# Unit scores of a slot: six units by query tile instead of by pair of heads

## The diff under test

Before, units 0 to 2 held the first pair of heads and units 3 to 5 the second: query tile 3 of both heads (512 keys each), then query tiles 2 and 0 (384 and 128 keys, two maxima), then query tile 1 (256 keys). After, units 0 to 3 hold query tiles 3 and 2 of the first pair and of the second, unit 4 holds query tile 1 of all four heads, and unit 5 query tile 0 of all four. Each unit has one maximum. The mask tile becomes four blocks wide, for unit 5.

```diff
--- before.py
+++ after.py
@@ -133,7 +133,7 @@
 
         ident = sb("ident", [P, P])
         identb = sb("identb", [P, P], BF16)
-        maskneg = sb("maskneg", [P, 2, P], BF16)
+        maskneg = sb("maskneg", [P, G, P], BF16)
         before = sb("before", [P, P], BF16)
         onesb = sb("onesb", [P, P], BF16)
         iota_i = sb("iota_i", [P, 64], I32)
@@ -561,7 +561,7 @@
             pool.affine_select(out=ident[:, :], in_=ident[:, :], compare_op=ALU.not_equal, fill=1.0, base=0,
                                pattern=[[-1, P]], channel_multiplier=1).then_inc(s_pc, 1)
             pool.affine_select(out=maskneg[:, :, :], in_=maskneg[:, :, :], compare_op=ALU.is_ge, fill=MASKED, base=0,
-                               pattern=[[0, 2], [-1, P]], channel_multiplier=1).then_inc(s_pc, 1)
+                               pattern=[[0, G], [-1, P]], channel_multiplier=1).then_inc(s_pc, 1)
             pool.affine_select(out=before[:, :], in_=before[:, :], compare_op=ALU.is_ge, fill=0.0, base=-1,
                                pattern=[[1, P]], channel_multiplier=-1).then_inc(s_pc, 1)
             pool.affine_select(out=upto[:, :, :], in_=upto[:, :, :], compare_op=ALU.is_ge, fill=0.0, base=0,
@@ -867,28 +867,28 @@
                         if u == 0:
                             pe.wait_ge(s_st[gu // 2], ST * b + (ahead + 1) * ST)
                         pe.wait_ge(s_red, due(6 * slot + u - 1))
-                        pair, kind = u // 3, u % 3
 
                         def scores(dst, h, qt, start):
-                            pe.matmul(dst, qs[0:MROW, p1, h, qt * P:(qt + 1) * P], ks[0:MROW, p1, h, 0:(qt + 1) * P],
+                            pe.matmul(dst, qs[0:MROW, p1, G * gu + h, qt * P:(qt + 1) * P], ks[0:MROW, p1, G * gu + h, 0:(qt + 1) * P],
                                       start=start, stop=False, skip_group_check=True)
 
                         def mask(dst, m):
                             return pe.matmul(dst, identb[:, :], maskneg[:, 0:m, :], start=False, stop=True, skip_group_check=True)
 
-                        for j in range(2):
-                            h = G * gu + 2 * pair + j
-                            if kind == 0:
-                                scores(pU[:, q, j, :], h, 3, True)
-                                last = mask(pU[:, q, j, 3 * P:4 * P], 1)
-                            elif kind == 1:
-                                scores(pU[:, q, j, 0:3 * P], h, 2, True)
-                                scores(pU[:, q, j, 3 * P:4 * P], h, 0, False)
-                                last = mask(pU[:, q, j, 2 * P:4 * P], 2)
-                            else:
-                                scores(pU[:, q, 0, 2 * j * P:(2 * j + 2) * P], h, 1, j == 0)
-                                if j:
-                                    last = mask(pU[:, q, 0, :].rearrange("p (h b k) -> p h b k", h=2, b=2)[:, :, 1, :], 2)
+                        if u < 4:
+                            pair, qt = u // 2, 3 - u % 2
+                            for j in range(2):
+                                scores(pU[:, q, j, 0:(qt + 1) * P], 2 * pair + j, qt, True)
+                                last = mask(pU[:, q, j, qt * P:(qt + 1) * P], 1)
+                        elif u == 4:
+                            for j in range(2):
+                                for i in range(2):
+                                    scores(pU[:, q, j, 2 * i * P:(2 * i + 2) * P], 2 * j + i, 1, i == 0)
+                                last = mask(pU[:, q, j, :].rearrange("p (h b k) -> p h b k", h=2, b=2)[:, :, 1, :], 2)
+                        else:
+                            for h in range(G):
+                                scores(pU[:, q, 0, h * P:(h + 1) * P], h, 0, h == 0)
+                            last = mask(pU[:, q, 0, :].rearrange("p (h k) -> p h k", h=G), G)
                         last.then_inc(s_u, 1)
                     elif name == "PV":
                         if k == 0 and g == 0:
@@ -1056,15 +1056,13 @@
                         if u == 0:
                             dve.wait_ge(s_spl, due(4 * slot - 4))
                         dve.wait_ge(s_u, 6 * slot + u + 1)
-                        pair, kind = u // 3, u % 3
-                        hs = slice(2 * pair, 2 * pair + 2)
-                        if kind == 0:
-                            last = dve.tensor_reduce(nmax[q][:, hs, 3], pU[:, u % 2, :, :], AX.X, ALU.max, negate=True)
-                        elif kind == 1:
-                            dve.tensor_reduce(nmax[q][:, hs, 2], pU[:, u % 2, :, 0:3 * P], AX.X, ALU.max, negate=True)
-                            last = dve.tensor_reduce(nmax[q][:, hs, 0], pU[:, u % 2, :, 3 * P:4 * P], AX.X, ALU.max, negate=True)
+                        if u < 4:
+                            pair, qt = u // 2, 3 - u % 2
+                            last = dve.tensor_reduce(nmax[q][:, 2 * pair:2 * pair + 2, qt], pU[:, u % 2, :, 0:(qt + 1) * P], AX.X, ALU.max, negate=True)
+                        elif u == 4:
+                            last = dve.tensor_reduce(nmax[q][:, :, 1], pU[:, u % 2, :, :].rearrange("p j (h k) -> p (j h) k", h=2), AX.X, ALU.max, negate=True)
                         else:
-                            last = dve.tensor_reduce(nmax[q][:, hs, 1], pU[:, u % 2, 0, :].rearrange("p (h k) -> p h k", h=2), AX.X, ALU.max, negate=True)
+                            last = dve.tensor_reduce(nmax[q][:, :, 0], pU[:, u % 2, 0, :].rearrange("p (h k) -> p h k", h=G), AX.X, ALU.max, negate=True)
                         last.then_inc(s_red, 1)
                     elif name == "N":
                         slot, gm, q = 4 * b + (g - 1), (g - 1) % 4, pb if g else (pb + 1) % 2
```

## What the kernel has to compute

```python
scores = jnp.einsum('bhqd,bhkd->bhqk', q, k) * (1.0 / np.sqrt(HD))
causal = (jnp.arange(t)[:, None] >= jnp.arange(t)[None, :]).astype(scores.dtype)
scores = scores * causal - (1.0 - causal) * NEG
attn = jax.nn.softmax(scores, axis=-1)
out = jnp.einsum('bhqk,bhkd->bhqd', attn, v)
```

## Baseline

| what | before |
|---|---|
| time, median of 3 runs | 672.2 us (668.4 to 674.61) |
| profiled execution: its time / its span | 668.21 / 666.4 us |
| TensorE matmul busy | 519.3 us (78%) |
| VectorE busy | 448.7 us (67%), 1402 instructions |
| ScalarE busy | 379.7 us (57%) |
| GpSimd busy | 366.1 us (55%) |
| chain that ended last, by engine | PE 41%, issue 15%, DVE 13%, DMA 13%, POOL 11%, ACT 4% |

### Its profile

The page is one execution under the profiler, slowest core; times in us unless marked ns, Lnnn a source line. Parts: engine busy times, 40 slices in busy tenths (PEclk is TensorE's granted clock), DMA queues, the critical chain, the costliest instruction groups (busy, mean ns, idle before and its releaser), DMA issues.

```text
span 666.4 us, 17040 instructions
## 1 busy us (share of the span) xinstructions
PE 519.3 (78%) x4293; PEld 342.8 (51%) x4326; DVE 448.7 (67%) x1402; ACT 379.7 (57%) x915; POOL 366.1 (55%) x577
## 2 busy tenths in 40 slices
PE   2168999998798798898797997511599999999930
PEld 0034445454454354354353552211589999989930
DVE  4357767878679579678577783436267777767726
ACT  4316776876776676777676767420255555555520
POOL 7113444754875875865765848574144545454544
PEclk9999999999999899999899998755599999999985
DMA  2434334243243243343376402732222222222228
GB/s 78 107 98 115 102 106 120 89 117 103 87 127 98 82 125 95 105 118 84 100 219 164 128 3 66 246 133 80 50 56 66 59 60 67 59 60 60 60 90 288
DMA packets 61937, 67.79 MB, mean 102 GB/s; under 512 B 8402, under 2 KB 52245, under 8 KB 59456
## 3 DMA queue, kind: packets, MB, share of 16 engines
q1 hardware_dynamic: 56128, 58.22, 31.5%
q0 software_dynamic: 4608, 8.47, 4.0%
q10 hardware_dynamic: 1152, 0.53, 0.3%
HBM read 44.63 MB, written 21.12 MB: 99 GB/s over the span
## 4 chain that ended last, share of the span: by engine, by line
PE 41%; issue 15%; DVE 13%; DMA 13%; POOL 11%; ACT 4%; SPq 1%; POOLq 1%; DVEq 1%; ACTq 0%
DMA result_rows<-yg,ydest 9%; PE pO L843 8%; PE pU L873 7%; PE pS L859 6%; PE pU L991 4%; PE pS L1001 4%; PE pM L831 3%; PE pU L877 3%; POOL pr L595 3%; POOL routed_rows L642 2%; PE pM L921 2%; POOL rstd L607 2%; ACT yg L789 1%; DMA ks<-k_parts 1%; PE pM L946 1%
## 5 line engine op out<-in xcount | busy, mean ns | idle before, releaser
L699 ACT ACTIVATE pr<-pS 128x512 f32<-128x512 f32 (+1 forms) x352 | 188.3, 559 | 81.1 <-PE pS L859 73.4
L873 PE MATMUL pU<-ks,qs 96*128 96x512 bf16 (+3 forms) x512 | 115.9, 307 | 24.2 <-DMA ks<-k_parts 17.5
L655 POOL DMA_INDIRECT result_rows<-yg,ydest x80 | 79.2, 990 | 96.0 <-ACT yg L789 81.1
L843 PE MATMUL pO<-pr,va 128*9 128x512 f32 (+3 forms) x1024 | 94.6, 442 | 26.2 <-POOL pr L595 21.7
L595 POOL TENSOR_SCALAR_AFFINE_SELECT pr<-pr 128x512 f32<-128x512 f32 x128 | 81.2, 638 | 58.5 <-ACT pr L699 56.6
L1062 DVE TENSOR_REDUCE nmax<-pU 128x2 f32<-128x1024 f32 x64 | 78.4, 1225 | 50.1 <-PE pU L877 48.0
L859 PE MATMUL pS<-qs,ks 128*128 128x256 bf16 (+3 forms) x480 | 107.5, 298 | 5.1 <-ACT pr L699 4.2
L642 POOL DMA_INDIRECT routed_rows<-rows,dest x64 | 65.6, 1025 | 53.6 <-DVE res_row L1180 33.8
L1001 PE MATMUL pS<-qs,xnT 128*128 x640 | 87.2, 280 | 0.2 <-issue 0.2
L873 PEld LDWEIGHTS pU<-ks,qs 96*128 96x128 bf16 x512 | 45.5, 99 | 80.5 <-issue 29.9
L877 PE MATMUL pU<-maskneg,identb 128*128 128x256 bf16 (+1 forms) x320 | 82.1, 257 | 0.0
(11 more groups left out here) (168 smaller groups left out, 852.4 us busy)
## 6 DMA issues: line engine op xcount, KB each, us to landing
ks<-k_parts SPq DMA_DIRECT2D x48, 192.0 KB
qs<-q_parts SPq DMA_DIRECT2D x16, 384.0 KB
xg<-routed_rows SPq DMA_DIRECT2D x80, 65.0 KB, 1.9
w1s<-L_ffn_W SPq DMA_DIRECT2D x4, 1024.0 KB, 6.5
ks<-result_rows SPq DMA_DIRECT2D x8, 512.0 KB, 6.7
q_parts<-parts SPq DMA_DIRECT2D x16, 192.0 KB
k_parts<-parts SPq DMA_DIRECT2D x16, 192.0 KB, 2.7
qs<-q_parts SPq DMA_DIRECT2D x16, 192.0 KB
```

What stands on the lines that cost most here:

```text
L655: pool.indirect_dma_start(results[:, :], bass.IndirectOffsetOnAxis(ap=ydest[q][:, 0:1], axis=0), yg[q % 2][:, :], None, bounds_check=2 * B ...
L699: act.activation(prob_of[kb][:, h:h + nh, :], pS[:, (g + i) % 2, 0:nh * QN[kb]].rearrange("p (h q) -> p h q", h=nh), ACT.Exp, scale=SCALE) ...
L843: last = pe.matmul(pO[32 * h:32 * h + HD + 1, kb * P:T], va[pvp][:, kb, G * gm + h, :], prob_of[kb][:, h, :], start=(kb == 0), stop=(kb == ...
L873: pe.matmul(dst, qs[0:MROW, p1, h, qt * P:(qt + 1) * P], ks[0:MROW, p1, h, 0:(qt + 1) * P], start=start, stop=False, skip_group_check=True)
```

## Measured

Run time went up by 0.59%.

The kernel after took 674.8 us, median of 20 runs (672.67 to 678.48), beside 671.86 us for the kernel before, median of 20 runs (667.25 to 676.77). The ratio is 1.0059, with a 95% interval from 1.0036 to 1.0081: about 4 us slower. The profiled execution took 674.6 us, its span 672.8 us.

The account below looks back on a forecast made before the run. The prediction took a ring of engines to bound the kernel, TensorE closest to its limit and VectorE next. Shorter waits, 4.7 us, less 0.7 us for the mask, gave about -4 us: 668 us, range 661 to 676.

Parts of the forecast that it names:

- The durations: VectorE's maxima take 6266 ns a slot instead of 6564: 298 ns less, 9.5 us over 32 slots.
- VectorE's maxima act on TensorE in one way: TensorE's scores wait only until the maximum two units before frees its half of PSUM: 11.9 us in 21 slots.
- The gain: TensorE's waits behind maxima, 11.9 us in 21 slots, shrink by 3.1 us, or 4.7 us in 32 slots.
- The added mask: One more mask matmul a slot on TensorE, its columns there before: about 0.02 us a slot, 0.7 us in all.
- The rival that was named: TensorE is the limit, added mask costs 0.219 us a slot, 7.0 us: 679 us; slower by over 1%: 0.15.

## Review

### Why the prediction was wrong

The prediction was 668 us, 4 us less than before; the kernel took 674.8 us, inside the range of 661 to 676 but on the other side, 0.59% slower (0.36% to 0.81%). That it lies in the range is no merit of the sum: the range was as wide as it was because of the scatter of single runs.

The main cause is the place that the longer maximum got. Unit 2's maximum went from 0.69 to 1.23 us, and right behind it in VectorE's order stand the router's two steps on the shared PSUM tile `pM`. TensorE's transposes of the attention output wait for those. Its matmuls' wait for the second of them, `base`, rose from nothing to 3.4 us between 150 and 420 us, in six waits. The step from the first to the second slot's output rose by 0.52 to 0.54 us in each of the four sequences of the loop, in one from 10.57 to 11.10. With unit 2's maximum taken over half of its keys and nothing else changed, that step was 10.57 us again and the time 672.3 us, 2.5 us below the kernel after by the medians. A second maximum put in front of unit 2's in the kernel before made the step 11.16 us; its time, 671.5 us, is not told apart from that of the kernel before (ratio 1.0017, 0.9987 to 1.0048). Single runs scatter with TensorE's mean granted clock, and against the straight line of time over clock through 56 runs of the kernel before, an estimate, the kernel after stands 4.9 us higher, with the halved maximum 1.2, and the kernel before with the second maximum 3.1. With the units of the change in another order, the short one as unit 2 again, the step was 10.46 us and the time 2.9 us less by the means (standard error 0.7), both kernels with an idle time of TensorE in each sequence's third slot filled with spare matmuls, so that the clock stayed up there (medians 669.2 and 666.0 us).

Point by point:

- The durations were right: maxima of 1024, 768 and 512 elements took 1225, 949 and 690 ns. VectorE's busy time fell by 5.0 us, not the 9.5 that the durations add up to. Records of maxima that follow each other directly overlap (one of 0.95 us started at 202.07 us, the next at 202.94); 64 such pairs at 0.08 us would be 5.1 us, an estimate.
- The step that failed was "VectorE's maxima act on TensorE in one way", by freeing a half of PSUM. They also stand in line in front of VectorE's other work, and TensorE waits for some of that: 3.4 us for `base` where the prediction had no such wait. Unit 2's maximum, 0.53 us longer, is in none of its terms for TensorE's waits. VectorE works its list in order, so which instruction stands behind a maximum matters more than the sum of them. The Trainium skill, PSUM — Partial Sum Buffer, section "Engine vs sequencer instructions", says that VectorE's queue is strictly first in, first out; the trace agrees, with `place` starting at 207.32 us behind the maximum that started at 206.18.
- The gain was mis-sized too. The prediction took TensorE to stand behind maxima for 11.9 us in 270 us, of which 3.1 were to go. But 9.6 of these were waits of weight loads, and the four waits of matmuls, 2.3 us, are in that figure a second time with their weight loads. The matmuls stood 2.3 us, less than the 3.1 that were to go; after the change they stood 1.0, so 1.3 us went.
- The added mask was charged 0.02 us a slot, and no run prices it by itself. In the other order, filled, which has the mask too, the 16 slots of the loop took 1.4 us more than in the kernel before filled; that is 0.09 us a slot for the new units as a whole in that order, and the mask's share of it isn't shown.
- The rival that was named, the added mask in full, had the side right and the cause wrong. The kernel with the units in another order has the added mask too, and took 666.0 us filled, 0.9908 of the kernel before; the kernel before filled took 665.9 us, 0.9934 of it. At 0.219 us a slot the mask would have taken 3.5 us in the 16 slots of the loop, where the whole difference between these two was 1.4.
- The clock isn't the cause. It explains why single runs scatter: one run of the kernel before took 666.21 us at a mean granted clock of 0.936, another 674.25 us at 0.922. But the mean was 0.929 over the 20 runs of the kernel after, which is no lower than the 0.926 over 56 of the kernel before. And with that idle time filled, and no third slot of the loop at half clock, the loop's four sequences still took 199.3 us against 195.6 in the kernel before filled. Half clock does explain a part of the 6.4 us between the two profiled executions: four stretches at half clock in the loop against two, about 1.6 us each.

What stays open: the 1.4 us that the loop's four sequences take more in the other order than in the kernel before, both filled. A part shows in the step from the second to the third slot's output: without half clock it is about 0.27 us longer in every kernel with the new units (14.52 to 14.58 against 14.25 to 14.29), in either order of them and with unit 2's maximum halved. Most of that is the mark it is counted from: from VectorE's layer-norm step `mv` just before the second slot's copy to the third slot's, it is 14.71 to 14.73 us with the new units and 14.65 to 14.66 before, all filled. No run tells whether scores or maxima make the rest.

### What to carry to other kernels

When work on an engine that runs in order is regrouped, don't add up the durations alone: for each place that gets longer, list what stands behind it and who waits for that. Here a saving of 0.3 us a slot cost more than it gave, because half a microsecond went in front of a PSUM read that another engine waits for; the same instructions in another order gave 2.9 us back. Before waits are added up, look whether two rows show the same one. Where runs of one kernel scatter by more than the effect, steps between repeated landmarks in the trace, and kernels with the source of the scatter taken away, tell more than run times.

### What the runs showed of the hardware

- In the profiled executions an idle time of 2.5 us of TensorE was followed by a stretch at half clock in two of four otherwise equal places before and in all four after. A step with one took about 1.6 us more (15.9 us against 14.3 in the kernel before). Matmuls whose result is thrown away, put into the idle time, kept the granted clock at 1.00 there; with them the kernel before took 665.9 us against 671.2 (ratio 0.9934, 0.99 to 0.9969). Over 56 runs of the kernel before, from 664.97 to 678.76 us, time and mean granted clock have a correlation of -0.91. The Trainium skill, TensorE: Matmul & The Clock Gate, Part 1, says that the clock follows how busy the array has been of late; the trace agrees, with 0.83 as the mean granted clock from 219 to 229 us in the kernel after and 1.00 with the idle time filled.
- More instructions in the loop can have a price of their own. Ten more matmuls in the third slot of the kernel after raised the packets of the queue that loads TensorE's code from 21 to 30, with one stop of TensorE of 3.31 us and a step of 18.02 us instead of 11.95; the half clock from 240 to 246 us is a part of that step. Two longer matmuls for about the same time left the packets at 21, and the same ten in the kernel before left them at 20, as without them.
